# Attention passes of a graph network: one product of 24 columns per tile in place of three of 8

### What does this kernel compute?

```python
def gat_conv(x, ei, W, a_src, a_dst, b, heads, out_ch):
    n = x.shape[0]
    h = (x @ W).reshape(n, heads, out_ch)
    alpha_src = jnp.sum(h * a_src, axis=-1)
    alpha_dst = jnp.sum(h * a_dst, axis=-1)
    src, dst = (ei[0], ei[1])
    e = jax.nn.leaky_relu(alpha_src[src] + alpha_dst[dst], 0.2)
    m = jax.ops.segment_max(e, dst, num_segments=n)
    ex = jnp.exp(e - m[dst])
    s = jax.ops.segment_sum(ex, dst, num_segments=n)
    alpha = ex / (s[dst] + 1e-16)
    out = jax.ops.segment_sum(alpha[:, :, None] * h[src], dst, num_segments=n)
    return out.reshape(n, heads * out_ch) + b
```

### Which lines change?

For each tile one matmul writes the three parts beside each other, into rows 1 to 3 of the PSUM tile, where three matmuls added them up in row 1. VectorE copies the third part to SBUF, adds the second and then the first, and only then adds the gathered value. The tally `scores` counts seven steps a group where it counted four.

```diff
--- before.py
+++ after.py
@@ -1344,7 +1344,7 @@
         key_down = Tally(ph, "key_down", n4)
         filled = Tally(ph, "filled", n4, ahead=2)
         masked = Tally(ph, "masked", 2 * n4)
-        scores = Tally(ph, "scores", 4 * n4)
+        scores = Tally(ph, "scores", 7 * n4)
         score_up = Tally(ph, "score_up", n4)
         topped = Tally(ph, "topped", n4)
         top_up = Tally(ph, "top_up", n4)
@@ -1448,11 +1448,10 @@
                 e.wait_ge(brought[buf(mid)].sem, brought[buf(mid)].at(it, 1 + mid // n4))
                 e.wait_ge(key_down.sem, key_down.at(it, mid + 1))
                 for t in range(GT):
-                    for a in range(3):
-                        last_i = e.matmul(sm[:, 1, t * heads:(t + 1) * heads], equal_b[buf(mid)][:, t, :],
-                                          cut[mid % 2][:, a, t, :], start=a == 0, stop=a == 2)
+                    last_i = e.matmul(sm[:, 1:4, t * heads:(t + 1) * heads], equal_b[buf(mid)][:, t, :],
+                                      cut[mid % 2][:, :, t, :], start=True, stop=True)
                 last_i.then_inc(filled.sem, 1)
-                e.wait_ge(scores.sem, scores.at(it, 4 * mid + 2))
+                e.wait_ge(scores.sem, scores.at(it, 7 * mid + 5))
                 e.transpose(sm[0:W, 2, :], score[:, :, :].rearrange("p t h -> p (t h)"), self.ident[:, :]).then_inc(score_up.sem, 1)
             sums(1)
             if mid is not None:
@@ -1488,16 +1487,22 @@
                 e.tensor_copy(c3[:, 2], r[:, 1]).then_inc(cuts.sem, 1)
             if mid is not None:
                 e.wait_ge(filled.sem, filled.at(it, mid + 1))
+                e.wait_ge(message.sem, message.at(it, mid))
+                e.tensor_copy(score[:, :, :], by_tile(sm[:, 3, 0:W])).then_inc(scores.sem, 1)
+                e.wait_ge(scores.sem, scores.at(it, 7 * mid + 1))
+                e.tensor_tensor(score[:, :, :], by_tile(sm[:, 2, 0:W]), score[:, :, :], ALU.add).then_inc(scores.sem, 1)
+                e.wait_ge(scores.sem, scores.at(it, 7 * mid + 2))
+                e.tensor_tensor(score[:, :, :], by_tile(sm[:, 1, 0:W]), score[:, :, :], ALU.add).then_inc(scores.sem, 1)
+                e.wait_ge(scores.sem, scores.at(it, 7 * mid + 3))
                 e.wait_ge(gathered[buf(mid)].sem, arrived(gathered, it, mid))
-                e.wait_ge(message.sem, message.at(it, mid))
-                e.tensor_tensor(diff[:, :, :], by_tile(sm[:, 1, 0:W]), rows_mid[:, :, HF:FG], ALU.add).then_inc(scores.sem, 1)
-                e.wait_ge(scores.sem, scores.at(it, 4 * mid + 1))
+                e.tensor_tensor(diff[:, :, :], score[:, :, :], rows_mid[:, :, HF:FG], ALU.add).then_inc(scores.sem, 1)
+                e.wait_ge(scores.sem, scores.at(it, 7 * mid + 4))
                 e.scalar_tensor_tensor(score[:, :, :], diff[:, :, :], 0.2, diff[:, :, :], ALU.mult, ALU.max).then_inc(scores.sem, 1)
             if mid is not None:
                 e.wait_ge(score_up.sem, score_up.at(it, mid + 1))
                 e.wait_ge(masked.sem, masked.at(it, 2 * mid + 2))
                 e.tensor_tensor_scan(run[0:W, :], m[0:W, 0:P], sm[0:W, 2, :], 0.0, ALU.add, ALU.max).then_inc(scores.sem, 1)
-                e.wait_ge(scores.sem, scores.at(it, 4 * mid + 3))
+                e.wait_ge(scores.sem, scores.at(it, 7 * mid + 6))
                 e.tensor_tensor_scan(top[0:W, ::-1], m[0:W, P:0:-1], run[0:W, ::-1], 0.0, ALU.add, ALU.max).then_inc(topped.sem, 1)
             if mid is not None:
                 e.wait_ge(top_up.sem, top_up.at(it, mid + 1))
@@ -1507,7 +1512,7 @@
                 e.wait_ge(m_kept.sem, m_kept.at(it, mid + 1))
                 weight = by_tile(sm[:, 1, 0:W])
                 e.tensor_copy(weight, rows_mid[:, :, HF:FG]).then_inc(scores.sem, 1)
-                e.wait_ge(scores.sem, scores.at(it, 4 * mid + 4))
+                e.wait_ge(scores.sem, scores.at(it, 7 * mid + 7))
                 hs = by_head(rows_mid[:, :, 0:HF], heads)
                 e.tensor_tensor(hs, hs, over(weight, ch), ALU.mult).then_inc(message.sem, 1)
             if new is not None:
```

### Where does the old version spend its time?

How to read it: one execution, slowest core, us unless ns; L and a number is a source line. 1 busy time by engine, 2 the same in 40 slices (tenths; PEclk the granted TensorE clock), 3 DMA queues, 4 the chain that set the end, 5 groups by cost and what they waited for, 6 DMA issues and landing times. The chain is left out here.

```text
span 19810.3 us, 259675 instructions
## 1 busy us (share of the span) xinstructions
PE 9340.9 (47%) x75166; PEld 8125.4 (41%) x75166; DVE 6569.0 (33%) x23859; ACT 5745.2 (29%) x13581; POOL 11255.4 (57%) x11927
## 2 busy tenths in 40 slices
PE   5555542545444563333332233333244333678776
PEld 4444441444444562333332233332233332566665
DVE  4444453444444563222225222223311112211111
ACT  2444431444444551111111111111111111233332
POOL 4666656444444675555556555554766665466664
PEclk8666555666666785666665566666555555688887
DMA  4333331111111471333332333333222222233332
GB/s 135 131 134 133 131 103 63 60 57 60 57 60 57 175 247 59 106 111 107 106 111 81 96 111 107 107 110 101 55 72 72 72 72 59 87 118 121 118 119 85
DMA packets 892345, 1963.96 MB, mean 99 GB/s; under 512 B 390262, under 2 KB 468498, under 8 KB 851039
## 3 DMA queue, kind: packets, MB, share of 16 engines
q1 hardware_dynamic: 443487, 856.27, 12.6%
q0 software_dynamic: 356624, 577.60, 11.1%
q10 hardware_dynamic: 91936, 527.01, 6.7%
HBM read 1094.82 MB, written 894.33 MB: 100 GB/s over the span
## 5 line engine op out<-in xcount | busy, mean ns | idle before, releaser
L113 POOL DMA_INDIRECT eg_got<-gat_table,edge_rows x4983 | 4716.5, 947 | 3342.8 <-PE eg_ps_sum L1424 1537.2
L113 POOL DMA_INDIRECT e_got<-table,edge_rows x3322 | 3147.6, 948 | 2136.3 <-issue 980.9
L1452 PE MATMUL eg_small<-eg_cut,eg_equal_b 128*128 128x8 bf16 (+1 forms) x14976 | 809.0, 167 | 4445.0 <-issue 3956.0
L118 POOL DMA_INDIRECT sorted_rows<-sort_rows,sort_dest x1661 | 1614.0, 972 | 1712.9 <-ACT sort_rows L1064 1202.2
L1452 PEld LDWEIGHTS eg_small<-eg_cut,eg_equal_b 128*128 128x128 bf16 x14976 | 618.9, 101 | 4667.1 <-issue 4565.7
L1431 ACT ACTIVATE eg_outs<-eg_ps_sum 128x544 f32<-128x544 f32 (+1 forms) x1248 | 680.0, 545 | 5926.9 <-PE eg_ps_sum L1424 3585.6
L1424 PE MATMUL eg_ps_sum<-eg_got,eg_equal 128*128 128x136 f32 (+1 forms) x9984 | 2071.2, 382 | 282.1 <-DVE eg_got L1512 253.6
L1424 PEld LDWEIGHTS eg_ps_sum<-eg_got,eg_equal 128*128 128x128 f32 x9984 | 1966.1, 291 | 345.3 <-ACT eg_outs L1431 194.4
L1493 DVE TENSOR_TENSOR eg_diff<-eg_small,eg_got 128x128 f32<-128x128 f32 (+1 forms) x312 | 79.1, 254 | 4028.0 <-PE eg_small L1452 3835.9
L946 DVE SCALAR_TENSOR_TENSOR sort_junk<-sort_ps_bc,sort_num,sort_before 128x128 bf16<-128x128 f32 (+3 forms) x1664 | 817.3, 547 | 918.0 <-remote 873.2
L1738 DVE TENSOR_SCALAR e_got<-e_ps_second 128x512 f32<-128x512 f32 x416 | 285.8, 691 | 2215.3 <-DMA sorted_rows<-sort_rows,sort_dest 1620.9
(11 more groups left out here) (515 smaller groups left out, 21040.0 us busy)
## 6 DMA issues: line engine op xcount, KB each, us to landing
gat_out<-eg_outs ACTq DMA_DIRECT2D x208, 1152.0 KB
eg_equal_b<-equal_d SPq DMA_DIRECT2D x312, 512.0 KB
out<-e_outs ACTq DMA_DIRECT2D x104, 1024.0 KB
values<-e_zeros_b SPq DMA_DIRECT2D x104, 768.0 KB
values_q<-e_zeros_b SPq DMA_DIRECT2D x104, 768.0 KB
sort_value<-values_q SPq DMA_DIRECT2D x104, 768.0 KB
e_value<-values SPq DMA_DIRECT2D x104, 768.0 KB
eg_got<-gat_table,edge_rows POOLq DMA_INDIRECT x4983
```

The lines of the kernel that those rows point to most:

```text
L113: return e.indirect_dma_start(out, None, table, bass.IndirectOffsetOnAxis(ap=index, axis=0), **kw)
L118: return e.indirect_dma_start(table, bass.IndirectOffsetOnAxis(ap=index, axis=0), rows, None, **kw)
L1452: last_i = e.matmul(sm[:, 1, t * heads:(t + 1) * heads], equal_b[buf(mid)][:, t, :], cut[mid % 2][:, a, t, :], start=a == 0, stop=a == 2)
```

### How fast was the old version?

| | value |
|---|---|
| runs, median (lowest to highest) | 20033.07 us (19821.12 to 20106.11) |
| profiled execution, its time | 19812.23 us |
| profiled execution, its span | 19810.3 us |
| granted TensorE clock, mean of the span | 0.644 |
| busy over the span: TensorE, VectorE, ScalarE, GpSimd | 9340.9, 6569.0, 5745.2, 11255.4 us |
| stretch from 7710 to 16610 us, which holds the three passes: busy TensorE, VectorE, ScalarE, GpSimd | 3158.28, 2278.42, 1574.57, 5235.19 us |
| the same stretch: granted clock, DMA share | 0.58, 0.30 |

### What was predicted before the run?

The prediction took GpSimd's gathers and their waits for TensorE's sums to set the pace. A gain of 950 us less 100 us for VectorE made 850 us, hence 19,180 us, 8 times in 10 between 18,300 and 19,750 us.

### Did it help?

New time over old: 1.0246, so slower.

The changed kernel takes 20245.5 us (median of 10 runs, 20217.98 to 20279.19). It is slower: the ratio to the kernel before is 1.0246, with a 95% interval of 1.0223 to 1.0268. The ratio leaves out disturbed runs of the kernel before, so it is more than the quotient with the median of all its runs, 19922.01 us. Of the profiled executions, the span grew from 19810.3 to 20186.4 us.

A forecast was written before the change was run, and what follows sets the result against it.

The forecast's parts named there:

- That sums come late because products stand ahead of them: In the three attention passes: 1537.2 us of GpSimd's idle time ends with TensorE's sums, late because 48 products stand ahead.
- That fewer products shorten the pauses, 950 us: In the attention passes: removing 32 of 48 pairs a group gains 950 us of GpSimd's waits, at most 1,900 us.
- VectorE's steps, 0.9 us a group and 100 us in all: On the path from products to sums: three more VectorE operations, some 0.9 us, up to 280 us, 100 us counted.
- The strongest way to the other side, 20,310 us: In the passes: gathers' traffic fixes the pauses, each group only gains VectorE's 0.9 us; 20,310 us; slower by over 2%: 0.05.

### Why was the prediction wrong?

I forecast 19,180 us, 4% faster; the kernel became 2.5% slower.

Some words first. For each group of edges TensorE makes four sums. In its queue the first stands ahead of the products that spread `alpha_dst`, the second behind them and behind the scores that VectorE makes of them. GpSimd's gathers wait for such sums. The first two passes have eight heads and are called wide, the third has one.

**That sums come late because products stand ahead of them: half right.** In the wide passes the awaited sum does stand behind the products, but their number hardly matters. I read the single products some 2 us apart as instructions that reach TensorE slowly while gathers run. The changed kernel shows something else: all its 16 products start within 0.56 us, and the last one's signal comes 17 us later, 3.1 us after the last gather has ended. Before the change, the signal of 48 products came 3.4 us after it. The start of a matmul's record is not its execution: the Trainium skill, page "Perfetto Trace Analysis", section "Tensor Engine Instruction (MATMUL, LD_WEIGHTS)", has the reported start at the prefetch of the data and the end computed from a model. The trace agrees: the record of the last product ends at 9110.5 us and its semaphore is written at 9127.89.

**That fewer products shorten the pauses, 950 us: this is the step that failed.** It took the pause to shrink with the number of entries. But in the wide passes the pause consists of about 3.1 us after the last gather, then the way from the products' signal to the sum that GpSimd waits for. Taking away 32 of 48 products shortened the first part by 0.3 us, and left the second as it was: 3.84 us, when VectorE's new steps are left out. With one product a group the kernel did take 0.967 of the time of before. I put that down to where the product then runs, just behind a pause in the wide passes, and not to the work saved, since the same gain (0.970) came with all 16 products kept and only the first sum moved behind them. Where the single product met running gathers, in the third pass, its signal too came 3.0 us after the last of them.

**What I did not see: the third pass, and the largest part of the loss.** I had put its wait down to the products as well. But before the change the third pass paused for the first sum, which stands ahead of the products; scores and second sum then ran beside the next four gathers. The pause was 3.9 us. With 16 products that first sum is signalled while the gathers still run, so they go on by four tiles and then pause for the second sum, which stands behind products, scores and the scores' transpose: 7.2 us. The pass went from 2451 to 2775 us. With the fewer products alone, VectorE's part left out, it took 2686 us and the kernel 1.011 of the time before; with VectorE's steps alone, on the same chip, it took 2435 us.

**VectorE's steps, 0.9 us a group and 100 us in all: the size a group was right, the total too small.** On the path from the products' signal to the next gather they measured 1.0 us a group in the wide passes (3.84 to 4.83 us). I had let them count in about a third of the groups; with these steps alone the kernel took 1.012 of the time before, some 230 us of 19,514.

**The strongest way to the other side, 20,310 us, came within 65 us** of the measured 20,245.5 us. It held that the pause is fixed by the gathers' traffic and not by the number of products, so that each group only gains VectorE's 0.9 us, and that is nearly what the wide passes show. I gave it too little weight, with 0.05 for slower by over 2%. Its nearness is in part chance: it had no word for the third pass, and it added 280 us to a start of 20,033 us, where the ratio of 1.0246 is worth some 490 us.

The main cause of the measured outcome, then: with the gathers running, TensorE's signal for the products comes only after a break in them, 3.1 us after the last gather where it was 3.4 us with three times the products, so that the products removed saved 0.3 us a group; the three VectorE steps lie behind that signal and cost 1.2%; and with the fewer products the third pass breaks for the second sum and not for the first, and the kernel without the VectorE steps took 1.1% longer. That the break is what counts is shown by the changed kernel with 3.5 us of idle arithmetic put on GpSimd ahead of each group's gathers: it took 0.961 of the time before, and the products' signal fell inside this rest 246 times out of 302.

### What carries over to other kernels?

When work is taken from an engine's queue, ask what the next engine really waits for and when that signal comes, and measure from the waiting side: matmul records that start together do not say that they are done. Where a signal arrives at a fixed time after some other event, the number of instructions ahead of it is not the lever; the order is, because it decides what stands between that signal and the one that restarts the producer. And a pause that can't be avoided should be spent on the nearest signal, with the long chain run beside the transfers that follow.

### What did the runs show of the hardware?

- TensorE finishes queued matmuls slowly while indirect gathers from GpSimd run, at a mean of one each 1.25 us (0.94 us busy and 0.30 us idle). After a break of some 3 us what is queued is signalled at once. The median distance from the last gather's end to the products' signal was 2.9 to 3.8 us in every pass of every kernel, with 48, 16 or a single product, but for the first two passes of the kernel with one product, where it ran just behind a pause.
- The slowness sets in only 4 to 5 us after the gathers resume. In the first pass of the changed kernel the sums whose last matmul starts 0.8 and 2.0 us after that are signalled 0.4 and 0.3 us later; behind one that starts 4.6 us after it the next signal comes 6.1 us later (medians); in the third pass of the kernel before, one that starts 4.0 us after it still takes 0.4 us. So a chain of work that follows the break at once can be done before the slowness sets in.
- In the kernel before, 26 to 34 products of a group start within about 1 us in the wide passes, and 23 to 26 in the third; the rest start singly or in small bursts, mostly 0.7 to 2.8 us apart. The Trainium skill, page "TensorE: Matmul & The Clock Gate", in its table of specifications, gives the engine's queue 64 entries, and 32 pairs of weight load and product are 64. The trace agrees: in the third pass the first sum's eight pairs, not yet signalled, stand ahead of 24 products. The 16 products of the changed kernel all start at once.
- The Trainium skill, page "SBUF — State Buffer", section "Who interferes with whom", says that "PE and ACT never wait on anyone" and that a DMA does not contend with a compute engine. That is said of SBUF's ports, and VectorE's operations did keep their 0.29 us while the gathers ran; TensorE's signal was 17 us late all the same. It is not TensorE alone: in the first pass of the changed kernel ScalarE's register, wait and branch instructions, 17 to 51 ns as a rule, took 0.5 us or more in 69 of 990 cases that began more than 4 us after the gathers resumed and before their next break, and in none of 1352 others. Whether the delay arises at SBUF, at the semaphores, in the queue or on a path that the engines share, no run here tells, nor whether it needs the large stores beside the gathers.
- A pass can settle in either of two rhythms with nearly the same instructions: 23.5 us a group, pausing for the first sum, or 27 us, pausing for the second. The trace shows how each can keep itself up. In the 27 us rhythm of the changed kernel's third pass the first sum's last matmul starts 4.1 us after the gathers resume and is signalled while they run; in the 23.5 us rhythm of the kernel before it starts 7.4 us after and is held until the break. Why 48 or 16 products led the third pass into the one or the other was not settled.
